# Graph layer and attention on eight cores: new load queues, fp32 products, fp32 scores in row groups, and new orders of work

### Which function is being tuned?

```python
def layernorm(x): m, v = mean(x, -1), var(x, -1); return (x - m) / sqrt(v + 1e-5)

# x: (64, 128, 256) fp32, adj: (128, 128) of 0 and 1; each core has 8 of the 64 matrices
h = maximum(layernorm(x), 0)
# graph layer
hw = h @ W                                     # W: (256, 256)
s1, s2 = hw @ a[:256], hw @ a[256:]
e = leaky_relu(s1[:, :, None] + s2[:, None, :], 0.2) * adj
att = softmax(e, -1)
x = x + elu(att @ hw + beta * hw)
# attention layer, 8 heads of 32
h = maximum(layernorm(x), 0)
q, k, v = split(h @ w_qkv)                     # w_qkv: (256, 768)
p = softmax(where(adj == 0, -inf, q @ k.T / sqrt(32)), -1)
o = (p @ v) @ w_proj + b_proj
x = x + o + layernorm(o) * ln_gamma + ln_beta
```

### Which lines change?

- Loads are issued by three engines: x, w_qkv and the late weights by SyncE, W, adj and beta by ScalarE, and a by GpSimd as four rows of 128. Unit 0 and unit 1 of x come in transfers of their own.
- W times a is made on TensorE: W and a are transposed, and four small products give the two columns.
- The graph product is one fp32 product of h and W for each half of the 256 rows; the high and low parts of h and W are gone. For group 0, x is only centred ahead of it, and the inverse deviation is put on when the product is copied.
- The probabilities of the graph layer are scaled by the inverse sum, and beta times the identity is added, ahead of their transposition; ScalarE copies the result, so that the product gives the elu's argument directly. `fold` and `middle_x` on VectorE make elu and add x; the missing -1 is folded into `lnb`.
- Queries and keys are kept in fp32. A head's score is one product of 32 rows; the four heads of a half lie on the four row groups of TensorE and write to four banks (2, 3, 6, 7 for all units). The mask is four products of 256 columns.
- Buffers of `p` and `p_t` are four instead of two. GpSimd replicates the inverse sums, which VectorE did before. The last two units take their deviation from a square root on ScalarE and a reciprocal on VectorE, in place of the power on GpSimd.
- The instruction lists of all engines are in new orders, with fewer `keep_warm` products: 17 instead of 29.

```diff
-            load_x(0)
-            for k in range(2):
-                a_k = gat_a[k * D:(k + 1) * D, :].rearrange("d a -> (d a)")
-                sp.dma_start(a_rows[:, k, :], broadcast(a_k, D)).then_inc(gat_loaded, 16)
-            sp.dma_start(wx[:, :, 0:D], gat_w.rearrange("(c p) f -> p c f", p=P)).then_inc(gat_loaded, 16)
...
+            for u in range(PAIR):
+                sp.dma_start(unit(xs, u), x_dram[:, u, :]).then_inc(x_loaded[u], 16)
+            for g in range(1, NG):
+                sp.dma_start(xs[g][:, :].rearrange("p (b d) -> p b d", d=D),
+                             x_dram[:, g * PAIR:(g + 1) * PAIR, :]).then_inc(x_loaded[g + 1], 16)
...
+            act.dma_start(wx[:, :, 0:D], gat_w.rearrange("(c p) f -> p c f", p=P)).then_inc(w_loaded, 16)
+            act.dma_start(adj_sb[:, :], adj).then_inc(adj_loaded, 16)
+            act.dma_start(gbeta[:, :], broadcast(gat_beta, 1)).then_inc(beta_loaded, 16)
...
+            pool.dma_start(a_rows[:, :], gat_a.rearrange("(r p) o -> r (p o)", p=P)).then_inc(a_loaded, 16)
...
+            def wa_product():
+                pe.wait_ge(wt_ready, 1)
+                pe.wait_ge(a_t_ready, 1)
+                for c in range(C):
+                    for f in range(C):
+                        mm = pe.matmul(banks[:, WA, 8 + 2 * c:10 + 2 * c], wt[:, f, c * P:(c + 1) * P],
+                                       a_t[:, :].rearrange("p (k f) -> p f k", f=C)[:, f, :], start=(f == 0), stop=(f == C - 1))
+                mm.then_inc(wa_done, 1)
...
-                three_products(HW[u][:, 0:DS], lambda i, c: h[i][:, c, b * N:(b + 1) * N],
-                               lambda j, c: w[j][:, c, :]).then_inc(hw_done, 1)
...
+                for c in range(C):
+                    mm = pe.matmul(banks[:, HW[u], 0:DS], h0[u // PAIR][:, u % PAIR, c, :], wx[:, c, :], start=(c == 0), stop=(c == C - 1))
+                mm.then_inc(hw_done, 1)
...
+            def mask_product(u):
...
+                for r in range(HC):
+                    pe.matmul(banks[:, S[u][r], 0:C * N], ident_bf[:, :], mask_add[:, :].unsqueeze(1).broadcast_to([P, C, N]),
+                              start=True, stop=False, skip_group_check=True)
+
+            def scores(u):
+                g, tok = u // PAIR, slice(u % PAIR * N, (u % PAIR + 1) * N)
+                pe.wait_ge(q_ready, g + 1)
+                pe.wait_ge(k_ready, g + 1)
+                for c in range(C):
+                    for r in range(HC):
+                        mm = pe.matmul(banks[:, S[u][r], c * N:(c + 1) * N], q[g][r * HD:(r + 1) * HD, c, tok],
+                                       k[g][r * HD:(r + 1) * HD, c, tok], start=False, stop=True, skip_group_check=True)
+                mm.then_inc(scores_done, 1)
...
-                dve.tensor_scalar(beta_sum0[g][:, :], sum0[g][:, :], gbeta[:, 0:1], None, ALU.mult)
-                dve.reciprocal(inv_sum0[g][:, :], sum0[g][:, :]).then_inc(inv0_ready, 1)
...
+            def p0_scale(u):
+                g, b = u // PAIR, u % PAIR
+                dve.wait_ge(inv0_ready, u + 1)
+                if u == 0:
+                    dve.wait_ge(beta_ready, 1)
+                dve.scalar_tensor_tensor(out=p0[g][:, b, :], in0=p0[g][:, b, :], scalar=inv_sum0[g][:, b:b + 1], in1=beta_ident[:, :],
+                                         op0=ALU.mult, op1=ALU.add).then_inc(p0_scaled, 1)
...
+            def fold(u, n):
+                dve.wait_ge(exp_ready, u + n)
+                dve.scalar_tensor_tensor(out=unit(exp_h, u, n), in0=unit(exp_h, u, n), scalar=1.0, in1=unit(xs, u, n),
+                                         op0=ALU.min, op1=ALU.add).then_inc(fold_ready, n)
+
+            def middle_x(u, n):
+                dve.wait_ge(fold_ready, u + n)
+                dve.scalar_tensor_tensor(out=unit(x1, u, n), in0=banks[:, ATT0[u], (u % PAIR) * D:(u % PAIR + n) * D], scalar=0.0,
+                                         in1=unit(exp_h, u, n), op0=ALU.max, op1=ALU.add).then_inc(x1_ready, n)
...
+            def maxima(u, j):
+                g, b = u // PAIR, u % PAIR
+                dve.wait_ge(scores_done, u + 1)
+                lo, hi = S[u][2 * j:2 * j + 2]
+                dve.tensor_reduce(neg_max[g][:, b, 2 * j:2 * j + 2, :],
+                                  banks[:, lo:hi + 1:hi - lo, 0:C * N].rearrange("p r (c n) -> p r c n", c=C),
+                                  AX_X, ALU.max, negate=True).then_inc(max_ready, 1)
...
+            def inverse_rep(u):
+                g, b = u // PAIR, u % PAIR
+                pool.wait_ge(inv_ready, u + 1)
+                pool.tensor_copy(inv_rep[g][:, b, :, :, :],
+                                inv_sum[g][:, b, :, :].rearrange("p r c -> p c r").unsqueeze(3).broadcast_to([P, C, HC, HD])).then_inc(inv_rep_ready, 1)
```

More of the change, by code:

```diff
@@ L116, in gat_transformer @@
         o_t = per_group("o_t", [P, PAIR, C * N])
-        res = per_group("res", [P, GW])
+        res = z
         y = exp_h
[L121 to L126, removed]
@@ L147, in gat_transformer @@
[L147 to L153, removed]
+        banks = ctx.enter_context(nc.psum_tensor("banks", [P, 8, 512], F32))
@@ L203, in _ @@
-            sp.dma_start(bias_rows[:, :], b_proj.rearrange("(a n) -> a n", a=1).broadcast_to([HD + 1, D])).then_inc(late_loaded, 16)
             for row, dst in ((ln_beta, lnb), (ln_gamma, gamma)):
[L205 to L216, removed]
+                sp.dma_start(dst[:, :], broadcast(row, D)).then_inc(ln_loaded, 16)
@@ L237, in _ @@
+            for u in range(B):
+                store(u)
             sp.wait_ge(out_stored, 16 * B)
@@ new lines, in p0_turn, with att0 @@
+            def p0_turn(u, n):
+                pe.wait_ge(p0_scaled, u + n)
+                for b in range(u % PAIR, u % PAIR + n):
+                    mm = pe.transpose(banks[:, P0[u], b * N:(b + 1) * N], p0[u // PAIR][:, b, :], ident[:, :])
+                mm.then_inc(p0_turned, n)
+            def att0(u, n):
+                pe.wait_ge(p0_t_ready, u + n)
+                for b in range(u % PAIR, u % PAIR + n):
+                    mm = pe.matmul(banks[:, ATT0[u], b * D:(b + 1) * D], p0_t[u // PAIR][:, b, :], hw[u // PAIR][:, b, 0:D],
+                                   start=True, stop=True)
+                mm.then_inc(att0_done, n)
@@ L241, in three_products, with z1_turn @@
+            def z1_turn(g):
+                pe.wait_ge(z1_ready, (g + 1) * PAIR)
+                for b in range(PAIR):
+                    for c in range(C):
+                        mm = pe.transpose(banks[:, Z1[g], c * TOK + b * N:c * TOK + (b + 1) * N],
+                                          z[g][:, b * D + c * P:b * D + (c + 1) * P], ident[:, :])
+                mm.then_inc(z1_turned, 1)
             def three_products(dst, lhs, rhs):
@@ new lines, in _ @@
+            k_product(1)
+            pe.wait_ge(inv_t_ready, 1)
+            p_turn(0, 0)
+            q_product(2)
+            pe.wait_ge(k_ready, 2)
+            z1_turn(3)
+            pe.wait_ge(p_ready, 4)
+            mask_product(2)
+            scores(2)
+            pe.wait_ge(q_ready, 3)
+            inv_turn(1)
+            k_product(2)
+            q_product(3)
+            pe.wait_ge(k_ready, 3)
+            p_turn(0, 1)
+            pe.wait_ge(inv_t_ready, 2)
+            p_turn(1, 0)
@@ new lines, in _ @@
+            pe.wait_ge(p_ready, 6)
+            mask_product(3)
+            scores(3)
+            pe.wait_ge(q_ready, 4)
+            inv_turn(2)
+            pe.wait_ge(p_t_ready, 2)
+            k_product(3)
+            pe.wait_ge(inv_t_ready, 3)
+            v_product(1)
+            pe.wait_ge(k_ready, 4)
+            p_turn(1, 1)
+            p_turn(2, 0)
+            pe.wait_ge(p_ready, 8)
+            mask_product(4)
+            scores(4)
+            pe.wait_ge(v_ready, 2)
+            inv_turn(3)
@@ new lines, in _ @@
+            p_turn(4, 1)
+            pe.wait_ge(p_ready, 12)
+            mask_product(6)
+            pe.wait_ge(y_ready, 1)
+            p_turn(5, 0)
+            scores(6)
+            pe.wait_ge(p_t_ready, 9)
+            inv_turn(5)
+            pe.wait_ge(p_t_ready, 10)
+            av(3)
+            pe.wait_ge(p_t_ready, 11)
+            av(4)
+            pe.wait_ge(inv_t_ready, 6)
+            p_turn(5, 1)
+            bias_product(1)
+            proj(1)
+            pe.wait_ge(o_t_ready, 5)
@@ new lines, in _ @@
+            p_turn(6, 0)
+            bias_product(2)
+            proj(2)
+            pe.wait_ge(p_ready, 14)
+            mask_product(7)
+            scores(7)
+            pe.wait_ge(p_t_ready, 12)
+            p_turn(6, 1)
+            pe.wait_ge(p_t_ready, 13)
+            inv_turn(6)
+            bias_product(3)
+            proj(3)
+            pe.wait_ge(y_ready, 3)
+            av(5)
+            pe.wait_ge(p_t_ready, 14)
+            bias_product(4)
+            proj(4)
+            pe.wait_ge(o_t_ready, 6)
@@ new lines, in _ @@
+            a_t_copy()
```

(96 more changed lines are left out.)

1207 lines of the change are left out of this document (540 added, 667 removed).

### What did one profiled run look like?

One profiled execution on the slowest core, in us unless ns is written; L12 is line 12 of the kernel. 1 busy time (PEld: TensorE's weight loads), 2 busy tenths in 40 slices (PEclk: granted clock), 3 DMA queues, 4 the chain that ended last, 5 costly groups with the idle time before them and its releaser, 6 DMA issues.

```text
span 98.4 us, 1944 instructions; the slowest of 8 cores (94.2 to 98.4 us)
## 1 busy us (share of the span) xinstructions
PE 81.2 (83%) x609; PEld 62.0 (63%) x609; DVE 72.1 (73%) x187; ACT 57.6 (59%) x208; POOL 47.9 (49%) x91
## 2 busy tenths in 40 slices
PE   5967009993595989989999999999999999999720
PEld 1313009772494936889788898976778777677400
DVE  4700696589969998999996936368879586779781
ACT  5000137552083455635479989989989989976100
POOL 6180057999005383944975800000329884727930
PEclk9999955699759999999999999999999999999998
DMA  1488994000000000000014424433443103010131
GB/s 21 120 155 284 294 211 127 0 0 0 0 0 0 10 0 0 3 0 3 0 38 103 103 57 106 106 86 81 107 107 87 53 3 105 2 53 3 57 109 53
DMA packets 6854, 6.52 MB, mean 66 GB/s; under 512 B 1051, under 2 KB 6588, under 8 KB 6844
## 3 DMA queue, kind: packets, MB, share of 16 engines
q1 hardware_dynamic: 6844, 6.39, 24.8%
HBM read 2.98 MB, written 1.05 MB: 41 GB/s over the span
## 4 chain that ended last, share of the span: by engine, by line
PE 59%; DVE 17%; DMA 9%; ACT 6%; SPq 3%; issue 2%; POOLq 1%; POOL 0%; DVEq 0%
PE bank L246 17%; DMA xs<-in_x_dram 9%; PE bank L390 9%; PE att_t L358 8%; DVE beta_sum L780 5%; PE bank L369 5%; PE att L338 4%; PE bank L288 4%; PE att L348 3%; PE att L343 3%; DVE h_lo L752 3%; PE bank L388 3%; ACT p L590 2%; PE bank L253 2%; PE bank L378 2%
## 5 line engine op out<-in xcount | busy, mean ns | idle before, releaser
L628 ACT ACTIVATE p<-att,neg_max 128x128 f32<-128x128 f32 x64 | 22.8, 381 | 1.2 <-DVE neg_max L844 1.2
L1038 POOL TENSOR_TENSOR var_eps<-moments,eps 128x2 f32<-128x2 f32 (+1 forms) x16 | 3.5, 220 | 38.1 <-DVE moments L865 21.1
L844 DVE TENSOR_REDUCE neg_max<-att 128x4 f32<-128x512 f32 x16 | 10.9, 684 | 4.7 <-PE att L348 4.6
L628 ACT ACTIVATION_READ_ACCUMULATOR p<-att,neg_max 128x1 f32 x64 | 14.1, 220 | 0.0
L246 PE MATMUL bank<-wx_hi,h_lo 128*128 128x258 f32 x16 | 6.0, 376 | 6.5 <-DVE h_lo L752 6.3
L396 PE MATMUL att<-warm 128*128 128x512 bf16 x29 | 9.8, 476 | 1.2 <-DVE warm L890 1.2
L1044 POOL TENSOR_TENSOR rstd<-var_eps,minus_half 128x2 f32<-128x2 f32 (+1 forms) x16 | 10.4, 651 | 0.6
L637 ACT ACTIVATE p_t<-att_t 128x512 f32<-128x512 f32 x16 | 9.7, 615 | 1.6 <-PE att_t L358 1.1
L358 PE MATMUL att_t<-ident,p 128*128 128x128 f32 x64 | 9.7, 277 | 0.0
L246 PE MATMUL bank<-h_hi,wq_lo 128*128 128x256 f32 x32 | 9.7, 302 | 0.0
L390 PE MATMUL bank<-wp,o_t 128*128 128x256 f32 x32 | 9.0, 405 | 0.0
(11 more groups left out here) (93 smaller groups left out, 234.6 us busy)
## 6 DMA issues: line engine op xcount, KB each, us to landing
stack<-qk SPq DMA_DIRECT2D x36, 64.0 KB, 2.0
xs<-in_x_dram SPq DMA_DIRECT2D x4, 256.0 KB, 9.4
out_dram<-exp_h SPq DMA_DIRECT2D x8, 128.0 KB, 1.7
wq<-in_L_gnn_w_qkv_dram SPq DMA_DIRECT2D x1, 768.0 KB, 10.6
a_rows<-in_L_gnn_a_dram SPq DMA_DIRECT2D x2, 128.0 KB, 5.5
wx<-in_L_gnn_W_dram SPq DMA_DIRECT2D x1, 256.0 KB, 5.9
wp<-in_L_gnn_w_proj_dram SPq DMA_DIRECT2D x1, 256.0 KB
lnb<-in_L_gnn_ln_beta_dram SPq DMA_DIRECT2D x1, 128.0 KB
```

The costliest lines, as they stand in the source:

```text
L628: ins = act.activation(p[u % 2][:, hh, :], att[c][:, h, :], ACT.Exp, bias=neg_max[g][:, b, hh:hh + 1], accum_out=sums[g][:, b, hh:hh + 1])
L844: dve.tensor_reduce(neg_max[g][:, b, c * HC:(c + 1) * HC], att[c][:, :, :], AX_X, ALU.max, negate=True).then_inc(max_ready, 1)
```

### How fast was the old version?

| what | us |
|---|---|
| time, median of 3 | 99.32 (99.29 to 100.59) |
| profiled execution's span, slowest core | 98.4 (cores 94.2 to 98.4) |
| PE busy | 81.2 |
| VectorE (DVE) busy | 72.1 |
| ScalarE (ACT) busy | 57.6 |
| GpSimd (POOL) busy | 47.9 |

### Did it help?

The edit saved 6.9% of the run time.

| what | before | after |
|---|---|---|
| time, median | 99.72 us (99.29 to 100.59, 4 runs) | 93.28 us (92.78 to 95.32, 4 runs) |
| ratio, 95% interval | | 0.931 (0.925 to 0.938) |
| span of the profiled execution, slowest core | 98.4 us | 91.0 us |
| its own time | | 92.78 us |
| first graph product starts | 14.64 us | 10.45 us |

The ratio and its interval come from the fast runs alone (the run of 95.32 us, for one, was slow), so they are not the quotient of the two medians.

The account below looks back on a forecast made before the run. A relay between engines bounds the front, TensorE the back. First scores 34 + (94.1 - 48.1) + 4.3 + 2 = 86.3 us, less about 0.5, +1 gaps, +4 tail: span 90, time 89.0 us, range 84.5 to 94.5.

Parts of the forecast that it names:

- The start: Front, up to the first graph product: W queue, short rows of a, W times a on TensorE; about 5.5 us earlier.
- The graph stage: Graph layers: VectorE loses beta_sum and h_lo operations, takes over additions to x; first scores near 34 us, before 48.1 us.
- 5 us per pair of matrices: Graph layers: gain counted from VectorE's changed work, bringing the first scores near 34 us.
- the 5.3 us that these operations had on the chain: Graph layers: four beta_sum operations on VectorE take 5.7 us, of which 5.3 us lie on the chain and go.
- The attention stage: From first scores to last projection: old 94.1 - 48.1, plus 4.3, plus 2, less about 0.5 idle, plus 1 us.
- the three products that now come behind the first scores: Attention: one V, K and Q product, about 1.44 us each, move behind scores(0); 4.3 us.
- dearer scores: Attention: fp32 scores in four row groups take 0.7 instead of 0.45 us per matrix; 2 us in all.
- gaps from the single set of score banks: Attention: some gaps on TensorE because only one set of banks holds the scores; +1 us.
- an old idle time: Attention: the old idle before the last projection goes; about half a microsecond less.
- The tail: End of the kernel, added behind the other terms for the span; 4 us.
- The step of the prediction that missed most: Final sum: from a span of 90 us to a time of 89.0 us, allowing that the front may do better.
- The rival: Attention: row groups do not overlap, 1.8 us per matrix, p_exp waits for scores; 102 us or more; chance of slower 0.04.

### Why was the prediction right, and which of its terms were not?

The main cause of the measured outcome: TensorE gets into its unbroken attention stage earlier, since less work stands ahead of it in the start and in the graph stage. On the slowest core the first score product came at 36.6 us instead of 48.2 us; 3.8 us of these 11.6 us were given back in the attention stage and 0.4 us in the tail, so that the span fell by 7.4 us and the time from 99.7 to 93.3 us, a ratio of 0.931 (0.925 to 0.938). Of the 7.4 us the start brought 4.2 us, and the graph and attention stages together 3.6 us, less the 0.4 us of the tail. For the start, a large part of the cause is shown by putting it back (2.3 us for the split of W and h). For the graph stage it is in part argued, as said below. The prediction was 89.0 us, with a range of 84.5 to 94.5 us: the direction and the range held, while the gain was forecast at 10 us and was 6.4 us.

**The start.** Forecast: the first graph product near 9 us, 5.5 us earlier, with W on its own queue, a in short rows, and W times a on TensorE. Measured: 10.45 us, 4.2 us earlier. The gain was forecast 1.3 us too large: the transposition of W, its copy, the small products and the copy of their result take from 7.6 to 10.2 us, and I had not counted them. In the old kernel the four reductions for W times a waited for the last of five loads, all on one semaphore, until 10.45 us, and ended at 12.2 us. What waiting for W and a alone would have brought there was not measured (timeline of the old kernel, slowest core, idle time in brackets):

```profile
10.45 0.42 DVE L731 CUSTOM_DVE_ANT_0 a_scratch<-wx,a_rows 128x256 f32<-128x256 f32 x1 [5.45 <-DMA gbeta<-in_L_gnn_beta_dram]
```

In the new kernel's start, dropping the split is the larger part: with h and W split again and three fp32r products, the first graph product came at 12.6 us (median of the cores, against 10.3 us, and 13.3 us in the old kernel), the first scores 3.0 us later, and the time was 96.8 us, ratio 0.966. The queue of its own for W did not do what was forecast: with all loads on one queue, W ahead of the later x, the first product came at 9.4 us (median), 0.9 us earlier. The kernel still took 94.6 us, ratio 0.943, as x of the next groups came later; so the three queues are worth about 1.2%, at another place.

**The graph stage.** Forecast: first scores near 34 us, from 5 us per pair of matrices. That is not a full sum: 9 us and four pairs are 29 us, and the other 5 us are not named. Measured: 36.6 us, or 26.2 us behind the first graph product instead of 25 us. VectorE's busy time in this stage fell by 7.6 us and the stage by 7.4 us, but that they are nearly equal is no proof: 4.3 us of TensorE's work only moved behind the first scores. Against a cause in VectorE's work alone stands the run with h and W split again, where VectorE had three more operations of 0.68 us in this stage and TensorE a lower clock (0.57 to 0.86 on the eight cores from 10 to 22 us, against 1.00), and the stage was 0.7 us longer. What the graph stage gained from VectorE's shorter list, from fewer blocked operations and from the new orders is not separated.

Nor was beta_sum what the prediction took it for. It took the 5.3 us that these operations had on the chain for their own cost. With them taken out of the old kernel, the time fell by 1.3% only (0.987). One takes 0.22 us where it is not held up; the 5.3 us were 2.99 us beside GpSimd's subtraction on w_qkv and 1.33 and 1.03 us beside its additions of x. Another VectorE operation ahead of it in the list, on 1x256 elements with both inputs in SBUF, can be caught in its place. Without beta_sum it took 3.1 to 3.6 us on four cores, where it fell beside GpSimd's 3.4 us operation, and 0.4 to 0.6 us on the four where it came first. These four had their first scores at 41.3 to 42.9 us, the others at 44.5 to 46.3 us, and the slowest core sets the time.

The Trainium skill, "SBUF — State Buffer", Who interferes with whom, has a rule for this: VectorE and GpSimd share one pair of SBUF ports under an exclusive lock, a VectorE operation with two SBUF inputs contends with a GpSimd instruction that reads SBUF, and the order of issue decides which of the two is blocked. The traces agree for GpSimd's subtraction: 3.61 us behind a 3.44 us operation that began 0.11 us earlier, and beside the same operation on another core VectorE's operations with an input in PSUM kept their length (h_lo 0.68 us). Beside GpSimd's `z`, with one SBUF input, the 1x256 operation took 0.45 us, though the first `z` had begun before it; there it was `z` that was long (1.61 us for two, 1.09 us elsewhere). So only some GpSimd operations held VectorE up here. The new kernel cuts the subtraction into three pieces of 1.34 us, and its longest waits beside them are 1.4 to 1.5 us; in one piece the wait was 3.56 us and the time 94.2 us (0.940, an interval that overlaps that of three pieces).

**The f16 split, which the forecast left out.** It counted the scores' change only as TensorE time. With VectorE work of the split's size put back between the copy of k and the scores (3.8 us for the first group, 0.7 us for the others) the new kernel took 98.4 us (0.981), so that 5 of the 7 points of the gain were gone. It was dearer than its own length: TensorE idled for 2.9 us, and on seven of eight cores its clock then fell from 2.4 to 1.2 GHz; on the slowest, 24 products took 5.33 us that take 2.85 us at full clock. With the V product of group 0 and the Q product of group 1 put ahead of the first scores it took 102.4 us, since the Q product waits for VectorE's low part of h. This shows that the new order needs the split to be gone. It does not show that the old kernel lost by it: there the copies of the split (2.47 us) ran beside 24 products of TensorE, and on the old chain the split's operations have 0.7 us.

**The attention stage.** Forecast: 52.8 us (the old 46.0, 4.3 for the three products that now come behind the first scores, 2 for dearer scores, 1 for gaps from the single set of score banks, less 0.5 for an old idle time). Measured: 49.7 us. That TensorE bounds the stage is right: it is busy for 49.06 of 49.7 us, and with the scores issued twice the stage took 3.6 us more, which is the added TensorE time, and the time rose to 96.7 us (0.965). The price of a matrix's scores was nearly right, 0.66 us on the chain where 0.7 us was forecast, against 0.45 us for the stacked form. The 2 us were mis-sized because it was applied to all eight: it holds for six, 1.2 us in all. The first two matrices of the old kernel did not use the stacks and took 1.74 and 1.81 us each with the mask, where the new kernel takes 1.10 us, which gives 1.3 us back. The two cancel. The 1 us for gaps did not come, and the 0.5 us did not go: TensorE waits for VectorE's `o_t` ahead of the last projection for 0.5 us as it did for 0.6 us. A few tenths of a microsecond of the difference stay unaccounted for. The Trainium skill, "TensorEngine Tiling (Array Packing)", Key Properties, says that tiles work independently and can run matmuls at the same time, and by its Theoretical Speedup a contraction of 32 gives up to 4 times. The trace agrees: 0.44 us for 16 further instructions, where 16 fp32 passes of 128 columns, 0.11 us each, would take 1.76 us.

**The tail and the time.** The tail was forecast at 4 us and was 4.7 us. With the square root on ScalarE the way from the last statistics to the last VectorE operation took 1.93 us instead of 2.07 us, but the statistics began 0.5 us late, as VectorE was still in the last operation of the matrix before, 1.07 us instead of 0.48 us, beside GpSimd's additions (VectorE, then GpSimd):

```profile
85.83 1.07 DVE L886 SCALAR_TENSOR_TENSOR exp_h<-exp_h,rstd,z 128x256 f32<-128x256 f32 x1
...
84.53 2.09 POOL L1121 TENSOR_TENSOR exp_h<-exp_h,z 128x256 f32<-128x256 f32 x3
```

The step of the prediction that missed most is the last: the parts, as forecast, sum to a span of 90.8 us, and I set the time below it, at 89.0 us. In the profiled execution the time was 92.78 us for a span of 91.0 us, 1.8 us above. That the 90.8 us fit the span of 91.0 us so well is luck: the scores were forecast 2.6 us too early, and the stage behind them 3.1 us too long.

**The rival.** Row groups one behind another, and 102 us, is refuted by the 0.44 us.

**What stays open.** The share of the new orders and of the work in single matrices was not measured by itself. Putting parts back cost 0.012 (one queue), 0.035 (three products for the graph product) and 0.05 (the f16 split), which is more than the 0.069 that the whole change brought, so these are not shares of it. Moving ScalarE's copies of w_qkv back in its list cost 1.4%, with intervals that just touch.

### What carries over to other kernels?

Ask of an operation that is long on the chain whether it is long by itself: compare its duration with that of the same shape elsewhere, and look at what ran on GpSimd at that moment. If it was blocked, removing it helps only where no other operation is caught in its place: here on four cores of eight, and not on the slowest. Shortening, splitting or moving GpSimd's operation is the other way; splitting cut the longest wait from 3.56 to about 1.4 us, though its worth in time is not settled. And a gap of TensorE ahead of a dense stage can be charged twice, once as idle time and once at the half clock behind it, as on seven cores of eight here. The time is the slowest core's: what happens on half of the cores only, like a collision that depends on when a load lands, still sets it.

### What did the runs show of the hardware that I had not expected?

- A VectorE operation of 1x256 elements took 3.1 to 3.6 us on four cores and 0.4 to 0.6 us on the other four of the same run, by whether it fell beside a GpSimd operation of 3.4 us.
- Beside that GpSimd operation, VectorE operations with one input in PSUM were not stretched (0.68 us for 512 columns), while the next one with both inputs in SBUF was (1.26 us instead of 0.41 us).
- A load can have 11.25 us on the chain of waits and have held its reader up for 0.33 us. The chain follows what ended last; acting on it made the kernel about 1.4% slower.
- Four row groups of 32 rows, in fp32 with weights of 128 columns, ran fully side by side: 0.44 us for 16 instructions.
- 2.9 us of TensorE idle time ahead of 24 products were followed on seven cores by a fall of the granted clock to half, 1.2 GHz; on the slowest these products took 5.33 us instead of 2.85 us. On one core of the same run the clock stayed at 1.00 in the same place (stage 50.1 us against 53.0 us on the slowest).
